# Two-layer graph network: z computed transposed, layer norm moved behind q, sum of squares by ones-matmuls

### What is the reference?

```python
def hypergraph_conv(x, adj, W, b):
    H = (adj != 0).astype(x.dtype)
    w = adj.reshape(N, -1)[:, :C]
    xw = jnp.einsum('ncd,hd->nch', x, W)
    Dn = jnp.einsum('nce,ne->nc', H, w)
    Dn = jnp.where(Dn > 0, 1.0 / Dn, 0.0)
    Be = H.sum(axis=1)
    Be = jnp.where(Be > 0, 1.0 / Be, 0.0)
    m = Be[:, :, None] * jnp.einsum('nce,nch->neh', H, xw)
    out = Dn[:, :, None] * jnp.einsum('nce,neh->nch', H, m)
    return out + b
...
h = jax.nn.relu(hypergraph_conv(x, adj, W1, b1))      # W1: 512 x 256
h = layer_norm(h, gamma, beta)
y = hypergraph_conv(h, adj, W2, b2)                   # W2: 256 x 512
x = _layernorm(x + (y + x), axis=-1)
```

### What does the change do?

- z is computed transposed: W1 is the stationary operand and vT streams past it, so that hidden units lie on partitions and nodes on columns; relu (with b1 as a bias for each partition) writes `hidT`, which q takes as it is. The transposes and their copies are gone. The scaling of nodes by `dinv` moves ahead of z: `dinv` goes out to memory, comes back as a row on all partitions, and VectorE multiplies it in as it takes v out of PSUM.
- The layer norm is applied behind q. W2 is scaled by gamma as before and then centred over the hidden units (4 matmuls with a constant matrix, once). A 257th column of W2, filled with 1/512, gives each node's mean. The sum of squares is taken by ScalarE's Square, adds on VectorE, a split into high and low parts (ScalarE, GpSimd), and 4 matmuls with ones for each graph; VectorE picks the diagonals. Variance and `rstd` (GpSimd's power) then come between q's matmuls and `whole`.
- The row sums of the next graph (`row_sum`) move into VectorE's q and p blocks; those of the first graph stand ahead of its first `combine`. The row load of the first graph goes ahead of its DMA transposes. The DMA transposes of the later graphs are issued after the sum of squares.
- u uses all eight PSUM banks, and the banks of the other blocks are dealt out anew. The result is written to `resid`.

```diff
 TensorE
-                for step in range(K + Q_LAG):
-                    j = step
-                    if j < K:
...
-                        for b in range(DB):
-                            mm = nc.tensor.matmul(banks[4 + j % 4][:, :], vT[:, b, j * P:(j + 1) * P],
-                                                  w1[:, b, :], start=(b == 0), stop=(b == DB - 1))
-                        mm.then_inc(z_done, 1)
-                    j = step - T_LAG
...
-                        for b in range(HB):
-                            mm = nc.tensor.transpose(banks[j % 2][:, b * P:(b + 1) * P],
-                                                     hid[:, j, b * P:(b + 1) * P], ident[:])
-                        mm.then_inc(tT_done, 1)
-                    j = step - Q_LAG
...
-                        for b in range(HB):
-                            mm = nc.tensor.matmul(banks[Q_BANK[j]][:, 0:D], hidT[:, j % 2, b, :], w2[:, b, :],
-                                                  start=(b == 0), stop=(b == HB - 1))
-                        mm.then_inc(q_done, 1)
+                for t in range(T):
+                    h, hb = t // HB, t % HB
+                    if hb == 0:
+                        pe.wait_ge(v_set, n * G + (h + 1) * DB)
+                    if h > 0:
+                        pe.wait_ge(relu_set, n * T + hb + 1)
...
+                    for b in range(DB):
+                        mm = nc.tensor.matmul(banks[Z_BANK[hb]][:, :], w1[:, b, hb * P:(hb + 1) * P],
+                                              vT[:, b, h * BANK:(h + 1) * BANK], start=(b == 0), stop=(b == DB - 1))
+                    mm.then_inc(z_done, 1)
+
+                def sum_squares(h):
+                    pe.wait_ge(sum_lo, n * CH + h + 1)
+                    pe.wait_ge(relu_set, n * T + HB + SUM_BANK[h] - Z_BANK[0] + 1)
+                    for part in range(2):
+                        mm = nc.tensor.matmul(banks[SUM_BANK[h]][:, :], ones[:], parts[:, part, :],
+                                              start=(part == 0), stop=(part == 1))
+                    mm.then_inc(sum_done, 1)
+
+                sum_squares(0)
+                for j in range(K):
+                    if j == PAIRS:
+                        sum_squares(1)
+                        pe.wait_ge(relu_set, (n + 1) * T)
+                    if j >= 6:
+                        pe.wait_ge(q_whole, n * K + j - 5)
+                    for b in range(HB):
+                        mm = nc.tensor.matmul(banks[Q_BANK[j]][:, 0:D + 1], hidT[:, b, j * P:(j + 1) * P], w2[:, b, :],
+                                              start=(b == 0), stop=(b == HB - 1))
+                    mm.then_inc(q_done, 1)
+
+                pe.wait_ge(sumsq_set, (n + 1) * K)
                 for j, blocks in P_ORDER:
                     for k in blocks:
                         if j < 2:
                             pe.wait_ge(q_lo, n * K + k + 1)
 ScalarE
+                for t in range(T):
...
+                    nc.scalar.activation(hidT[:, b, h * BANK:(h + 1) * BANK], banks[Z_BANK[b]][:, :],
+                                         ACT.Relu, bias=b1col[:, b:b + 1]).then_inc(relu_set, 1)
...
+                    nc.scalar.activation(square[:, b % 2, :], hidT[:, b, h * BANK:(h + 1) * BANK],
+                                         ACT.Square).then_inc(square_set, 1)
+                    if t == HB + 1:
+                        split_sum(0)
+                split_sum(1)
 VectorE, ahead of the first graph
             for k in range(K):
                 set_h16(0, k)
...
+            for k in range(K):
+                row_sum(0, k)
+            degree_inverse(0)
 VectorE, each graph
+                def variance(i):
+                    dve.wait_ge(meansq_set, n * CH + i // 2 + 1)
+                    for j in (2 * i, 2 * i + 1):
+                        dve.wait_ge(q_done, n * K + j + 1)
+                        mean = banks[Q_BANK[j]][:, D:D + 1]
+                        nc.vector.tensor_scalar(nvar[:, j:j + 1], mean, mean, meansq[:, j:j + 1],
+                                                ALU.mult, ALU.subtract).then_inc(nvar_set, 1)
+                    dve.wait_ge(nvar_set, n * K + 2 * i + 2)
+                    nc.vector.tensor_scalar(veps[:, 2 * i:2 * i + 2], nvar[:, 2 * i:2 * i + 2], -1.0, EPS,
+                                            ALU.mult, ALU.max).then_inc(veps_set, 1)
+
+                def store_q(j):
+                    dve.wait_ge(rstd_set, n * PAIRS + j // 2 + 1)
...
+                    nc.vector.scalar_tensor_tensor(whole[:, j % 2, :], banks[Q_BANK[j]][:, 0:D], rstd[:, j:j + 1],
+                                                   bw_row[:], ALU.mult, ALU.add).then_inc(q_whole, 1)
+
+                node_sums(0)
+                for i in range(PAIRS):
+                    variance(i)
+                    if i == 1:
+                        node_sums(1)
+                    if not last:
...
+                        row_sum(n + 1, i)
+                    store_q(2 * i)
+                    store_q(2 * i + 1)
                 dve.wait_ge(q_lo, n * K + K)
                 for j in range(K):
                     if j >= 2:
                         dve.wait_ge(p_lo, n * K + j - 1)
-                    combine(j, p_scaled, p_whole, banks[(4 + j) % 8])
-                    if not last and 2 <= j < 2 + K - SLOTS:
-                        set_h16(n + 1, j + SLOTS - 2)
+                    combine(j, p_scaled, p_whole, banks[P_BANK[j]])
+                    if not last:
+                        if j < K - SLOTS:
+                            set_h16(n + 1, SLOTS + j)
+                        else:
+                            row_sum(n + 1, j)
```

More of the change, by code:

```diff
@@ L30 @@
 HT_VECTOR = (2, 4, 6, 7)
-T_LAG = 5
-Q_LAG = 6
+U_BANK = (2, 3, 0, 1, 4, 5, 6, 7)
+Z_BANK = (4, 5, 6, 7)
+SUM_BANK = (4, 5)
+Q_BANK = (0, 1, 2, 3, 6, 7, 0, 1)
+P_BANK = (4, 5, 2, 3, 6, 7, 0, 1)
+S_BANK = (2, 3, 4, 5, 0, 1, 6, 7)
+S_BEFORE_U = (1, 2, 5, 6, 6, 6, 7, 8)
+P_BEFORE_S = (3, 4, 4, 4, 7, 8, 8, 8)
 def graph_kernel(nc: bass.Bass, x, adj, w1t, b1, gamma, beta, w2t, b2, out):
@@ L41, in graph_kernel @@
     CH = C // BANK
+    G = DB * CH
+    T = CH * HB
     PAIRS = K // 2
-    EARLY_SUMS = K // 2
+    KH = K // CH
     assert C == K * P and D * 2 == BANK and DH == BANK and K == 8 and SLOTS * 2 == K and N >= 3
+    assert CH == 2 and DB == 2 and HB == 4
     adj_rows = adj.rearrange("n (p k) e -> n p k e", k=K)
@@ L48, in graph_kernel @@
     out_rows = out.rearrange("n (p k) d -> n p k d", k=K)
+    degrees = nc.dram_tensor("degrees", [C], F32, kind="Internal").ap()
     with ExitStack() as ctx:
@@ L76, in graph_kernel @@
         ident = sb("ident", [P, P])
+        mean_w = sb("mean_w", [P, P])
+        ones = sb("ones", [P, P], F32R)
         scaled_lo = sb("scaled_lo", [P, 2, D])
@@ L79, in graph_kernel @@
         whole = sb("whole", [P, 2, D])
+        parts = sb("parts", [P, 2, BANK], F32R)
         gcol = sb("gcol", [P, HB])
         bcol = sb("bcol", [P, HB])
+        b1col = sb("b1col", [P, HB])
         half = sb("half", [P, K])
@@ L157, in load_adj, with load_weights_row @@
                 sp.dma_start(adj_sb[:, k % SLOTS, :], adj_rows[n, :, k, :]).then_inc(adj_in[k % SLOTS], 16)
+            def load_weights_row(n):
+                sp.dma_start(row[:], adj[n, 0, :].partition_broadcast(P)).then_inc(w_in, 16)
             def store_result(n):
@@ L199, in graph @@
                 if not last:
-                    for k in range(SLOTS, K):
+                    sp.wait_ge(v_set, (n + 1) * G)
+                    load_weights_row(n + 1)
+                    for k in range(SLOTS, K - 1):
                         sp.wait_ge(h16_set, (n + 1) * K + k - SLOTS + 1)
                         load_adj(n + 1, k)
-                        transpose_h(k - SLOTS)
+                    sp.wait_ge(sum_lo, (n + 1) * CH)
+                    load_adj(n + 1, K - 1)
+                    for k in range(SLOTS):
+                        transpose_h(k)
                     for i in range(PAIRS):
-                        sp.wait_ge(h16_set, (n + 1) * K + K - SLOTS + i + 1)
+                        sp.wait_ge(h16_set, (n + 1) * K + SLOTS + i + 1)
                         load_x(n + 1, i)
-                        transpose_h(K - SLOTS + i)
+                        transpose_h(SLOTS + i)
                 else:
@@ L259, in graph @@
                     nc.scalar.activation(mid[:, j, 0:D], whole[:, j % 2, :], ACT.Copy).then_inc(u_hi, 1)
[L261 to L281, removed]
@@ new lines, in split_sum @@
+                def split_sum(h):
+                    act.wait_ge(sqsum_set, n * CH * (HB - 1) + (h + 1) * (HB - 1))
+                    if h > 0:
+                        act.wait_ge(sum_done, n * CH + h)
+                    elif not first:
+                        act.wait_ge(sum_done, n * CH)
+                    nc.scalar.activation(parts[:, 0, :], sqsum[:, h, :], ACT.Copy).then_inc(sum_hi, 1)
+                if first:
```

(151 more changed lines are left out.)

200 lines of the change are left out of this document (68 added, 132 removed).

### What did one profiled run look like?

One profiled execution on the slowest core, in us unless ns is written; L12 is line 12 of the kernel. 1 busy time (PEld: TensorE's weight loads), 2 busy tenths in 40 slices (PEclk: granted clock), 3 DMA queues, 4 the chain that ended last, 5 costly groups with the idle time before them and its releaser, 6 DMA issues.

```text
span 747.9 us, 10308 instructions
## 1 busy us (share of the span) xinstructions
PE 721.9 (97%) x3080; PEld 559.4 (75%) x3080; DVE 547.9 (73%) x1244; ACT 330.1 (44%) x673; POOL 254.7 (34%) x306
## 2 busy tenths in 40 slices
PE   5599999999999999999999999999999999999995
PEld 4476888678886888858888588876888678885884
DVE  5488588776987679875797757878588776887535
ACT  3424365243742447333562437524365243742432
POOL 0112353133531344314353135422353134531334
PEclk9799999999999999999999999999999999999999
DMA  9920490206802096020931129120490207401001
GB/s 301 255 83 0 113 282 1 85 1 156 238 0 84 0 216 177 0 84 4 268 120 48 36 59 284 50 84 0 120 273 0 84 0 182 99 1 56 2 1 56
DMA packets 88563, 73.00 MB, mean 98 GB/s; under 512 B 70112, under 2 KB 70752, under 8 KB 88544
## 3 DMA queue, kind: packets, MB, share of 16 engines
q1 hardware_dynamic: 88544, 72.77, 35.6%
HBM read 47.58 MB, written 8.39 MB: 75 GB/s over the span
## 4 chain that ended last, share of the span: by engine, by line
PE 88%; DVE 4%; issue 2%; SPq 2%; ACT 2%; DMA 1%; POOL 1%; POOLq 0%; DVEq 0%
PE bank L653 16%; PE bank L726 16%; PE bank L718 15%; PE bank L696 15%; PE bank L646 14%; PE bank L737 10%; PE bank L705 4%; DVE feat L387 2%; SPq L171 2%; DVE hid L593 1%; DMA adj_sb<-in_adj 1%; ACT scaled_lo L309 1%; ACT HT L234 0%; ACT feat L224 0%; DMA HT<-H 0%
## 5 line engine op out<-in xcount | busy, mean ns | idle before, releaser
L653 PE MATMUL bank<-HT,mid 128*128 128x512 f32 x512 | 119.6, 394 | 8.6 <-POOL mid L338 8.6
L718 PE MATMUL bank<-w,hidT 128*128 128x256 f32 x512 | 119.8, 379 | 0.0
L653 PEld LDWEIGHTS bank<-HT,mid 128*128 128x128 f32 x512 | 97.3, 190 | 29.3 <-ACT mid L259 8.9
L726 PE MATMUL bank<-feat,H 128*128 128x512 f32 x512 | 119.0, 392 | 0.0
L737 PE MATMUL bank<-mid,HT 128*128 128x512 f32 x512 | 117.3, 389 | 0.0
L696 PE MATMUL bank<-w,vT 128*128 128x512 f32 x256 | 113.9, 592 | 0.0
L737 PEld LDWEIGHTS bank<-mid,HT 128*128 128x128 f32 x512 | 96.1, 188 | 20.0
L726 PEld LDWEIGHTS bank<-feat,H 128*128 128x128 f32 x512 | 96.1, 188 | 19.8
L646 PE MATMUL bank<-feat,H 128*128 128x512 f32 x448 | 103.6, 391 | 1.3 <-DVE feat L387 1.2
L718 PEld LDWEIGHTS bank<-w,hidT 128*128 128x128 f32 x512 | 92.9, 190 | 10.3
L646 PEld LDWEIGHTS bank<-feat,H 128*128 128x128 f32 x448 | 83.5, 188 | 21.4 <-issue 3.7
(11 more groups left out here) (51 smaller groups left out, 836.8 us busy)
## 6 DMA issues: line engine op xcount, KB each, us to landing
adj_sb<-in_adj SPq DMA_DIRECT2D x64, 512.0 KB, 5.4
x_sb<-in_x SPq DMA_DIRECT2D x32, 256.0 KB, 4.1
out<-hid SPq DMA_DIRECT2D x32, 256.0 KB, 2.7
w_row<-in_adj SPq DMA_DIRECT2D x8, 512.0 KB, 3.4
HT<-H SPq DMA_TRANSPOSE x64, 4.7
w<-in_w2t SPq DMA_DIRECT2D x1, 512.0 KB, 5.9
w<-in_w1t SPq DMA_DIRECT2D x1, 512.0 KB, 6.4
b_row<-in_b SPq DMA_DIRECT2D x1, 256.0 KB, 6.3
```

The lines of the kernel that those rows point to most:

```text
L653: mm = nc.tensor.matmul(banks[g][:, :], mid[:, k, part * D + b * P:part * D + (b + 1) * P], HT[:, k, h * BANK:(h + 1) * BANK], start=(k == ...
L718: mm = nc.tensor.matmul(banks[Q_BANK[j]][:, 0:D], hidT[:, j % 2, b, :], w2[:, b, :], start=(b == 0), stop=(b == HB - 1))
L726: mm = nc.tensor.matmul(banks[(4 + j) % 8][:, :], H[:, k, j * P:(j + 1) * P], feat[:, k, :], start=(k == 0), stop=(k == K - 1))
```

### What were the times without the change?

| | |
|---|---|
| time, median of 3 runs | 750.36 us (750.23 to 750.6) |
| profiled execution, its span | 747.9 us |
| TensorE matmul busy (PE) | 721.9 us, 97% |
| TensorE weight load busy (PEld) | 559.4 us, 75% |
| VectorE busy (DVE) | 547.9 us, 73% |
| ScalarE busy (ACT) | 330.1 us, 44% |
| GpSimd busy (POOL) | 254.7 us, 34% |
| share of the chain that ended last | PE 88%, DVE 4%, issue 2%, DMA queue of SyncE 2% |
| granted TensorE clock, by slice | 9 of 10 tenths or more, but for one slice near the start at 7 |

### Faster or slower?

New time over old: 1.017, so slower.

The changed kernel took 763.94 us (761.13 to 764.49), the kernel before 750.3 us: a ratio of 1.017 with a 95% interval of 1.016 to 1.018. It is slower, by about 13.6 us. The spans of the profiled executions are 762.0 us and 747.9 us, 14.1 us apart.

A forecast was written before the change was run, and what follows sets the result against it. The prediction took TensorE to set the time: 750.4 us, less 20.2 net for transposes and ones-matmuls, plus 2 for centring and 257th columns, 3 for the first graph and 1 for the chain behind q, gives 736 us, range 729 to 745.

The forecast's parts named there:

- TensorE sets the time, and the transposes go off its path: Every graph: TensorE runs without gaps; dropping transposes saves 27.5 us, added ones-matmuls cost 7.3 us, net 20.2 us less.
- The first graph loses 3 us to the row sums and about 2 us to the centring and the 257th column: First graph: row sums and earlier row load cost 3 us; centring, once, and 257th columns add about 2 us; both estimates.
- The longer chain behind q costs about 0.1 us a graph: Between q and p: variance, power, row sum, low part lengthen the chain; about 3.5 us cover leaves about 1 us in all.
- The strongest way to the other side: In q: VectorE falls behind, p waits 3 us a graph for low parts, 24 us, about 756 us; chance of slower 0.09.

### Why was the prediction wrong?

**The main cause, outright.** q's result goes to p in two parts: VectorE joins the full value, ScalarE rounds its high part, GpSimd subtracts to get the low part, and the join of a pair of node blocks needs that pair's `rstd`, which GpSimd's power gives. The change set four of VectorE's row sums, which read both their inputs from SBUF, into the stretch in which GpSimd computes the low parts that p waits for. While a row sum runs, a GpSimd subtraction that starts beside it hardly gets on: a pair of low parts took 2.46 us instead of 1.41 us. Since the next pair's power stands behind them in GpSimd's program, the loop of join, high part, two low parts and power turned in 4.16 us, against about 3.4 us that TensorE takes for a pair of q blocks. The stops in p then cost 2.67 us in six of the eight graphs and 3.1 us in the first, and in five of these seven TensorE's granted clock fell behind the stops: 26.7 us of span in all. With the row sums moved out of q the kernel took 739.4 us, 11 us less than the kernel before; with VectorE work of the same length in their place that reads PSUM, 740.1 us; with the same length reading two SBUF operands, 768.3 us. Whether one SBUF operand would do as much was not run; in the kernel before, a low part beside VectorE work with one took 1.27 us instead of 0.73 us.

The Trainium skill says so in "SBUF — State Buffer", section "Who interferes with whom": a VectorE instruction with two SBUF inputs contends with a GpSimd instruction that reads SBUF, and the second of them to start is blocked until the first has ended. The trace agrees: the second low part of the pair started 0.02 us behind the row sum of 1.21 us and took 1.78 us where it otherwise takes 0.72 us, so that it ended 0.59 us behind the row sum.

Point by point:

- *TensorE sets the time, and the transposes go off its path.* Right. From the start of z to that of p it took 28.61 us instead of 30.87 us, 2.26 us less a graph; 2.53 us was forecast (transposes 3.44 us, less 0.91 us for the ones-matmuls). The ones-matmuls cost more than their share of a long row of the same kind: 0.57 and 0.65 us from their starts to q's, 1.22 us a graph instead of 0.91 us.
- *The first graph loses 3 us to the row sums and about 2 us to the centring and the 257th column.* Right in size: its z starts 5.4 us later, 1.87 us of it for the centring. VectorE, at the row sums until then, starts its first store of the transposed H (HT) 3.09 us later; the DMA transposes had come 1.34 us later too, and how the two share the loss isn't shown.
- *The longer chain behind q costs about 0.1 us a graph.* This step failed. It took the low part at its mean in the kernel before, 0.83 us, and the row sum at 1.24 us, as if both could run at once, and compared only the last blocks with the 3.5 us of cover that q's last two blocks give p. The mean itself held a sign: the median there was 0.73 us and the longest 1.27 us, in a middle graph beside VectorE work that reads SBUF. It never closed the loop. Added up from start to start in the changed kernel: 0.52 us from a pair's first join to its high part, 0.49 us to the low parts, 2.42 us to the next power, 0.73 us to the next join are 4.16 us, above TensorE's 3.39 us. With low parts that take 1.41 us instead of 2.46 us it is about 3.1 us, below it, which is why the same chain costs nothing once the row sums are elsewhere. What was 0.1 us a graph in the forecast, about 1 us in all, cost about 19 us of stops and 7.6 us of clock: nearly 26 of the 28 us between the forecast and the measured time.
- *The strongest way to the other side: VectorE falls behind in q, p waits 3 us a graph, 756 us.* This is what came, with a chance of 9 in 100; the place and the size of the wait were right (2.67 us). The 756 us does not follow from it, as 24 us on top of the other terms is about 759 us. Its reason was only in small part right. In the first two pairs of blocks the join did stand 0.5 and 0.9 us behind the power for VectorE's row sum, but in the third, which p waited for, and in the fourth VectorE idled 1.26 us for GpSimd's power, and as much occupation from PSUM cost 0.7 us in the whole kernel.
- *No term for the clock.* A wait was priced at its own length only. Five times it cost 1.4 to 1.6 us more.

With the row sums kept out of q the kernel took 739.4 us, 3.4 us from the forecast of 736 us.

### What carries over to other kernels?

When work is moved into another stage of an engine that "has room", ask what runs beside it there: in this kernel a VectorE instruction that reads SBUF, set beside GpSimd work of the critical chain, cost 28 us more than one that reads PSUM, though both take 1.2 us. A mean well above the median of the same group (here 0.83 us against 0.73 us) is a reason to look at what stands beside the long ones. When a chain goes round between engines (here VectorE, ScalarE, GpSimd, VectorE), add up one whole turn, with what each engine's program puts ahead of the step, and compare it with the pace of the engine that must not wait; the latency of the last turn alone says nothing if every turn is too long. And look for a part of the kernel that runs without the suspect: the last graph, which had no row sums to do, showed p without a stop.

### What did the runs show of the hardware?

- The stop of GpSimd's subtraction by VectorE's row sum was nearly whole, not a shared slowdown: 1.78 us for a subtraction of 0.72 us, begun 0.02 us behind a row sum of 1.21 us. In p's block the same row sums took 1.35 us and the low parts beside them 1.35 us too; TensorE did not wait there.
- Two short stops of TensorE came before each of the five falls of its clock in p; in the last graph, without stops, the clock in p stayed at 1.00. In a middle graph it idled 0.84 and 1.23 us, the clock being at 1.00; then the profile reads, by stretches of 2 us (length, busy us and count of PE, PEld, DVE, ACT and POOL, granted clock, DMA share, GB/s):

```profile
273.00:275.00 2.00, 1.34 (x5) 1.14 (x6) 0.73 (x4) 0.18 (x1) 1.26 (x2) 0.91 0.00 0
275.00:277.00 2.00, 2.00 (x6) 1.52 (x6) 0.17 (x1) 0.62 (x2) 1.42 (x2) 0.50 0.00 0
277.00:279.00 2.00, 2.00 (x8) 1.59 (x7) 0.00 (x0) 0.00 (x0) 0.00 (x0) 0.73 0.00 0
279.00:281.00 2.00, 2.00 (x10) 1.66 (x9) 0.06 (x1) 0.64 (x2) 0.00 (x0) 1.00 0.00 0
```

  The granted clock goes to 0.50, which is the 1.2 GHz level, while TensorE is already busy again, and comes back by 279. In two graphs stops of the same length left it at 1.00; what sets those apart the runs don't tell.
- VectorE's small `tensor_scalar` on SBUF operands also stretched where GpSimd was at work: `meansq` (128x4) took 1.24 us beside GpSimd's subtraction of 1.27 us and 0.17 us without it. Whether it waited there for GpSimd was not tested.
